# Turning the edge network's output with full transposes, split before the turn instead of after it

## The edit

After the last stage VectorE now writes the biased output twice, in full (`net_full`) and rounded to fp32r into a tile `turned` that was cleared at the start, and subtracts the one from the other into the low part. In `turned` each group g has 128 columns: 32 for each j, of which the first three are the high part, the next three the low part. Four transposes of 128x128 turn it, and each j's six rows come out together. ScalarE copies the rows of j = 0, 1 and VectorE those of j = 2, 3. `rows` and `pick` now have 128 partitions, of which six are in use and the rest are zero. One convolution more of block 1 stands before the turn and one less behind it.

```diff
--- before.py
+++ after.py
@@ -63,8 +63,7 @@
 
 SEG = 3
 NX, N1, NY, NV = 12, 10, 18, 12
-LOW = 32
-PICK_ROWS = LOW + SEG
+PICK_ROWS = 2 * SEG
 
 
 A0, A1, A2, A3, D1, D3, S2, S3 = range(8)
@@ -173,7 +172,7 @@
         self.net = sem("net")
         self.net_vals = sem("net_vals")
         self.flipped = sem("flipped")
-        self.rows_high = sem("rows_high")
+        self.parted = sem("parted")
         self.rows_ready = sem("rows_ready")
 
 
@@ -219,6 +218,7 @@
         bd_cleared = top.enter_context(nc.semaphore("bd_cleared"))
         third_in = top.enter_context(nc.semaphore("third_in"))
         lift2_padded = top.enter_context(nc.semaphore("lift2_padded"))
+        turned_cleared = top.enter_context(nc.semaphore("turned_cleared"))
         roots = top.enter_context(nc.semaphore("roots"))
         prods = top.enter_context(nc.semaphore("prods"))
         x1_columns = nc.dram_tensor("x1_columns", [LEN, TOK], F32, kind="Internal").ap()
@@ -228,12 +228,15 @@
         const = sb("const", [P, CONST_COLS])
         coef = const[:, COEF:IDENT].rearrange("p (w k a) -> p w k a", w=2, k=KT)
         ident = const[:, IDENT:PICK]
-        pick_raw = const[0:PICK_ROWS, PICK:CONST_COLS]
+        pick_raw = const[:, PICK:CONST_COLS]
         ones = sb("ones", [CH, P])
-        pick = sb("pick", [PICK_ROWS, P], F32R)
+        pick = sb("pick", [P, P], F32R)
         zero_raw = sb("zero_raw", [P, 512])
         idle = sb("idle", [P, P])
         warm = sb("warm", [PICK_ROWS, 3])
+        turned = sb("turned", [P, SUBS, P])
+        both_parts = turned[:].rearrange("p g (j c) -> p g j c", j=J)
+        high_part, low_part = both_parts[:, :, :, 0:SEG], both_parts[:, :, :, SEG:2 * SEG]
         style = sb("style", [P, STYLE_COLS])
         modw = style[:, MODW:MODB].rearrange("p (m n) -> p m n", m=PAIRS)
         wio = style[:, WIO:STYLE_COLS].rearrange("p (q k o) -> p q k o", q=BLOCKS, k=KT)
@@ -284,7 +287,7 @@
         taps = sb("taps", [P, WINDOWS, TOK])
         h3 = taps[:, J - 1::J, :]
         res = sb("res", [P, SUBS, LEN])
-        rows = sb("rows", [PICK_ROWS, SUBS, 512], F32R)
+        rows = sb("rows", [P, SUBS, 512], F32R)
         z_hi = sb("z_hi", [P, J, TOK], F32R)
         z_lo = sb("z_lo", [P, J, TOK], F32R)
 
@@ -621,6 +624,7 @@
         n1, nz, nvb = (segments(net_two, n) for n in (N1, NY, NV))
         nz_sum, nvb_sum = (segments(net_sum, n) for n in (NY, NV))
         net_out = net_sum[:, 0:wide * J].rearrange("p (g j s) -> p g j s", g=SUBS, j=J)
+        net_full = net_one[:, 0:wide * J].rearrange("p (g j s) -> p g j s", g=SUBS, j=J)
         net_bank = bank[3]
         net_first, net_even, net_third, net_last = (segments(net_bank, n) for n in (N1, NY // 2, NV, J))
         net_odd = segments(net_bank[:, wide * NY // 2:wide * NY], NY // 2)
@@ -651,9 +655,7 @@
             if stage == 5:
 
                 for g in range(SUBS):
-                    for j in range(J):
-                        last = MM(net_bank[CH * j:CH * j + SEG, g * P:(g + 1) * P], net_out[:, g, j, :], ident,
-                                  start=True, stop=True)
+                    last = nc.tensor.transpose(net_bank[:, g * P:(g + 1) * P], turned[:, g, :], ident)
                 last.then_inc(E.flipped, 1)
 
         def widen(act, L):
@@ -772,28 +774,30 @@
                 dve.wait_ge(E.net, 5)
                 link(V.tensor_tensor(net_out.rearrange("p g j s -> p g s j"), net_last,
                                      tg[:, L, D3, :].unsqueeze(2).unsqueeze(3).to_broadcast([P, SUBS, SEG, J]), ALU.mult))
-                finish(V.tensor_scalar(net_out, net_out, bias[:, L * LAYERS + 3:L * LAYERS + 4], None, ALU.add))
-
-        def edge_rows(j, p0):
-            dst = rows[p0:p0 + SEG].rearrange("s g (b j o) -> s g b j o", b=GB, j=J)[:, :, :, j, :]
-            src = net_bank[CH * j:CH * j + SEG, :].rearrange("s (g b o) -> s g b o", g=SUBS, b=GB)
-            return dst, src
-
-        def rows_high_parts(act, L):
-            act.wait_ge(edge_sems[L].flipped, 1)
+                own_bias = bias[:, L * LAYERS + 3:L * LAYERS + 4]
+                dve.wait_ge(turned_cleared, 1)
+                V.tensor_scalar(net_full, net_out, own_bias, None, ALU.add).then_inc(E.parted, 1)
+                V.tensor_scalar(high_part.bitcast(F32R), net_out, own_bias, None, ALU.add).then_inc(E.parted, 1)
+                dve.wait_ge(E.parted, 2)
+                finish(V.tensor_tensor(low_part, net_full, high_part, ALU.subtract))
+
+        def rows_parts(eng, copy, L, own):
+
+            eng.wait_ge(consts, 1)
+            eng.wait_ge(edge_sems[L].flipped, 1)
             if L == 1:
 
-                act.wait_ge(S.conv_ready, SUBS)
-            for j in range(J):
-                dst, src = edge_rows(j, 0)
-                nc.scalar.activation(dst, src, ACT.Copy).then_inc(edge_sems[L].rows_high, 1)
-
-        def rows_low_parts(dve, L):
-            for j in range(J):
-                dve.wait_ge(edge_sems[L].rows_high, j + 1)
-                high, src = edge_rows(j, 0)
-                dst, _ = edge_rows(j, LOW)
-                V.tensor_tensor(dst, src, high.bitcast(F32), ALU.subtract).then_inc(edge_sems[L].rows_ready, 1)
+                eng.wait_ge(S.conv_ready, SUBS)
+            for j in own:
+                dst = rows[0:PICK_ROWS].rearrange("s g (b j o) -> s g b j o", b=GB, j=J)[:, :, :, j, :]
+                src = net_bank[CH * j:CH * j + PICK_ROWS, :].rearrange("s (g b o) -> s g b o", g=SUBS, b=GB)
+                copy(dst, src).then_inc(edge_sems[L].rows_ready, 1)
+
+        def rows_by_act(act, L):
+            rows_parts(act, lambda dst, src: nc.scalar.activation(dst, src, ACT.Copy), L, (0, 1))
+
+        def rows_by_dve(dve, L):
+            rows_parts(dve, V.tensor_copy, L, (2, 3))
 
 
         def conv_bank(g):
@@ -955,6 +959,7 @@
             def _(pool):
                 G.memset(bd[:], 0.0).then_inc(bd_cleared, 1)
                 G.memset(nx, 0.0).then_inc(ends_cleared, 1)
+                G.memset(turned[:], 0.0).then_inc(turned_cleared, 1)
                 G.memset(seeds[0], 0.0).then_inc(below_seeds, 1)
                 for L in range(BLOCKS):
                     second_lifts(pool, L, Link(pool, sems[L].lift2))
@@ -1173,7 +1178,7 @@
                 act.wait_ge(zeroed, 1)
 
                 for g in range(SUBS):
-                    nc.scalar.activation(rows[:, g, :], zero_raw[0:PICK_ROWS], ACT.Copy)
+                    nc.scalar.activation(rows[:, g, :], zero_raw[:], ACT.Copy)
                 act.wait_ge(const_in, 16)
                 nc.scalar.activation(pick[:], pick_raw, ACT.Copy).then_inc(consts, 1)
                 style_root(act, True)
@@ -1184,7 +1189,7 @@
                 nc.scalar.activation(warm[:, 1:2], zero_raw[0:PICK_ROWS, 0:1], ACT.Silu)
                 for c in range(UBUFS):
                     piece_high(act, c)
-                rows_high_parts(act, 0)
+                rows_by_act(act, 0)
                 z_high_parts(act, 0)
                 for c in range(UBUFS):
                     act.wait_ge(S.piece_lo, c + 1)
@@ -1206,7 +1211,7 @@
                             load_piece(act, n - 1 + RAWS)
                         piece_high(act, n)
                 nc.scalar.activation(warm[:, 2:3], zero_raw[0:PICK_ROWS, 0:1], ACT.Gelu)
-                rows_high_parts(act, 1)
+                rows_by_act(act, 1)
                 z_high_parts(act, 1)
 
                 def activate(h):
@@ -1257,7 +1262,7 @@
                 net_values(dve, 0, link, 3)
                 net_values(dve, 0, link, 4)
                 keep(dve, 1, 4)
-                rows_low_parts(dve, 0)
+                rows_by_dve(dve, 0)
                 z_low_parts(dve, 0)
                 keep(dve, 1, 5)
 
@@ -1306,7 +1311,7 @@
                 turn(SUBS - 1)
                 net_values(dve, 1, link, 3)
                 net_values(dve, 1, link, 4)
-                rows_low_parts(dve, 1)
+                rows_by_dve(dve, 1)
                 z_low_parts(dve, 1)
 
                 def rows_of_heads(q):
@@ -1330,7 +1335,7 @@
 
 
 
-BETWEEN = (1, 2, 3, 3, 1, 5)
+BETWEEN = (1, 2, 3, 3, 2, 4)
 
 WARM_UPS = (6, 3, 5)
 
@@ -1381,7 +1386,7 @@
     const[:, COEF:IDENT] = coef.reshape(P, -1)
     const[:, IDENT:PICK] = np.eye(P, dtype=f)
     pick = const[0:PICK_ROWS, PICK:CONST_COLS]
-    for at in (0, LOW):
+    for at in (0, SEG):
         pick[at, P - 2] = 1
         pick[at + 1, :INNER] = 1
         pick[at + 2, P - 1] = 1
```

## The program it belongs to

```python
def _layer(x, style, w, b, mw, mb, typ):
    s = style @ mw.T + mb
    weight = SCALE * w * s[:, None, :, None]
    demod = lax.rsqrt(jnp.sum(weight * weight, axis=(2, 3)) + EPS)
    weight = weight * demod[:, :, None, None]
    ...   # same: conv; upsample: transposed conv, blur; downsample: blur, strided conv
TYPES = ('same', 'upsample', 'same', 'downsample')
def _cond_ref(x, style, weights, biases, mod_w, mod_b):
    out = x
    for i, typ in enumerate(TYPES):
        out = _layer(out, style, weights[i], biases[i], mod_w[i], mod_b[i], typ)
    return out
...
x = x + _L0_ffn_ref(_L0_cond_ref(x, cond_512, ...), L0_ffn_w_gate_up, L0_ffn_w_down)   # silu(gate) * up, down
x = x + _L1_ffn_ref(_L1_cond_ref(x, cond_512, ...), L1_ffn_up, L1_ffn_down, L1_ffn_perm)  # 16 heads, gelu
```

## The kernel as it stood

| | us |
|---|---|
| time, median of 3 (range) | 186.99 (185.97 to 187.51) |
| span of the profiled execution (slowest of 8 cores, 178.5 to 181.5) | 181.5 |
| PE busy | 170.7 (94%) |
| PE weight loads busy | 134.5 (74%) |
| DVE, ACT, POOL busy | 77.7, 54.0, 72.9 |
| L655, the narrow turning products: 64 records of 128x128 | 272 ns each, overlapping |
| L789, ScalarE's copies of the turned rows, high part: x8 | 4.7, 589 ns each |
| L827, edge products, 35x512: x8 | 389 to 498 ns each, overlapping |

### One profiled run, no edit

One profiled execution on the slowest core, in us unless ns is written; L12 is line 12 of the kernel. 1 busy time (PEld: TensorE's weight loads), 2 busy tenths in 40 slices (PEclk: granted clock), 3 DMA queues, 4 the chain that ended last, 5 costly groups with the idle time before them and its releaser, 6 DMA issues.

```text
span 181.5 us, 2531 instructions; the slowest of 8 cores (178.5 to 181.5 us)
## 1 busy us (share of the span) xinstructions
PE 170.7 (94%) x970; PEld 134.5 (74%) x970; DVE 77.7 (43%) x192; ACT 54.0 (30%) x95; POOL 72.9 (40%) x77
## 2 busy tenths in 40 slices
PE   7699999998999999999999999999999999999980
PEld 6598567987878888888888888887788899765310
DVE  7668899337433223213030303503343583732350
ACT  6232293005404143318131323011200003517540
POOL 4587750099300764481735537940000000260052
PEclk9999999999999999999999999999999999999999
DMA  6599737954389997345040000000023338262023
GB/s 123 170 260 269 274 110 202 215 146 135 81 206 255 244 282 227 77 145 176 3 128 0 0 0 4 0 0 0 0 116 101 103 115 190 78 161 70 0 100 135
DMA packets 15244, 22.24 MB, mean 123 GB/s; under 512 B 1824, under 2 KB 10656, under 8 KB 14976
## 3 DMA queue, kind: packets, MB, share of 16 engines
q1 hardware_dynamic: 12032, 13.49, 28.4%
q10 hardware_dynamic: 2560, 6.49, 12.5%
q0 software_dynamic: 640, 2.10, 3.6%
HBM read 14.99 MB, written 3.15 MB: 100 GB/s over the span
## 4 chain that ended last, share of the span: by engine, by line
PE 78%; DVE 6%; DMA 6%; ACT 4%; issue 2%; SPq 1%; POOLq 1%; POOL 1%; ACTq 0%; DVEq 0%
PE bank L892 14%; PE bank L893 14%; PE bank L891 14%; PE bank L819 8%; PE bank L633 3%; ACT hid L1214 3%; DVE rows L796 3%; PE bank L1138 3%; DMA style<-in_style 2%; PE bank L1123 2%; DMA xin<-x_rows 2%; PE bank L540 2%; PE bank L541 2%; PE bank L827 1%; PE bank L534 1%
## 5 line engine op out<-in xcount | busy, mean ns | idle before, releaser
L887 POOL TENSOR_TENSOR u_lo<-raw,u_hi 128x1024 fp32r<-128x1024 f32 (+1 forms) x11 | 26.5, 2413 | 47.6 <-ACT d_hi L881 36.6
L893 PE MATMUL bank<-z_hi,u_lo 128*128 128x512 f32 (+1 forms) x84 | 32.7, 390 | 0.0
L891 PE MATMUL bank<-z_hi,u_hi 128*128 128x512 f32 (+1 forms) x84 | 32.7, 389 | 0.0
L892 PE MATMUL bank<-z_lo,u_hi 128*128 128x512 f32 (+1 forms) x84 | 32.7, 389 | 0.0
L1270 DVE TENSOR_TENSOR hid<-hid,bank 128x512 f32<-128x512 f32 (+1 forms) x11 | 7.6, 688 | 57.2 <-PE bank L893 57.2
L819 PE MATMUL bank<-taps,xin 128*126 128x128 f32 (+1 forms) x192 | 23.9, 277 | 0.7 <-issue 0.4
L819 PEld LDWEIGHTS bank<-taps,xin 128*126 128x126 f32 (+1 forms) x192 | 22.2, 190 | 2.7 <-issue 2.7
L982 POOL DMA_INDIRECT picked<-x_columns,pcol_i x4 | 4.0, 1006 | 38.4 <-DMA x_columns<-columns 37.6
L892 PEld LDWEIGHTS bank<-z_lo,u_hi 128*128 128x128 f32 (+1 forms) x84 | 15.6, 185 | 3.5
L891 PEld LDWEIGHTS bank<-z_hi,u_hi 128*128 128x128 f32 (+1 forms) x84 | 15.6, 185 | 3.5
L893 PEld LDWEIGHTS bank<-z_hi,u_lo 128*128 128x128 f32 (+1 forms) x84 | 15.6, 185 | 3.5
(11 more groups left out here) (150 smaller groups left out, 238.8 us busy)
## 6 DMA issues: line engine op xcount, KB each, us to landing
raw<-in_gu ACTq DMA_DIRECT2D x7, 512.0 KB, 4.7
raw<-in_dn ACTq DMA_DIRECT2D x7, 256.0 KB, 6.8
raw<-in_gu SPq DMA_DIRECT2D x3, 512.0 KB, 7.8
taps<-taps SPq DMA_DIRECT2D x8, 192.0 KB, 3.5
taps<-taps SPq DMA_DIRECT2D x4, 288.0 KB, 3.7
xin<-in_xc SPq DMA_DIRECT2D x1, 1024.0 KB, 8.2
res<-in_xr SPq DMA_DIRECT2D x1, 1024.0 KB, 7.3
x_rows<-res SPq DMA_DIRECT2D x4, 256.0 KB, 2.7
```

The costliest lines, as they stand in the source:

```text
L887: last = G.tensor_tensor(low, src, high.bitcast(F32), ALU.subtract)
L891: MM(dst, a_hi, b_hi, start=first, stop=False)
L892: MM(dst, a_hi, b_lo, start=False, stop=False)
L893: return MM(dst, a_lo, b_hi, start=False, stop=final)
```

## A guess before measuring

TensorE, busy 94% of the span, was taken as the bound. Gains of 1.2 us in the second block and 1.5 in the first made 2.7, cut to 2.4 for later waits: 184.6 us, range 183.3 to 186.3.

## Measured

The edit saved 0.76% of the run time.

| | before | changed |
|---|---|---|
| time, median of 6 (range), us | 186.93 (185.97 to 187.51) | 185.53 (184.99 to 186.73) |
| ratio, 95% interval | | 0.9924 (0.9895 to 0.9953) |
| span of the profiled execution, us | 181.5 | 184.9 |
| spans of its eight cores, us | 178.5 to 181.5 | 180.7 to 184.9 |

The kernel became 1.4 us faster, 0.8%. The two profiled spans can't be compared as wholes: in the changed kernel's profile all eight cores also ran the feed-forward part at a granted clock of 0.81 for some 20 to 40 us, in that of the kernel before none did. That profile may not show how the kernel before ran when it was timed: its longest span lies 4.5 us and more under each of its measured times (185.97 to 187.51), while in every recorded execution of the other kernels, and of the kernel before on the later chips, that distance was 1.8 to 2.8 us.

The account below looks back on a forecast made before the run.

Parts of the forecast that it names:

- within 1%: Whole kernel: the case that the time changes by no more than 1% either way; chance 0.33.
- faster by over 1%: Whole kernel: the case that the time falls by more than 1%; chance 0.62.
- the first block's split: First block, ahead of the transposes: two more VectorE operations end near 40.2, when TensorE comes free; 0.3 us counted as lost.
- TensorE bounds both stretches: Between edge network and edge products, both blocks: TensorE time is what counts, busy 94% of the span; both lie on the path.
- the 0.84 and 0.23 us waits before the edge products: First and second block: TensorE's waits of 0.84 and 0.23 us go, as ScalarE and VectorE make two copies each, side by side.
- the split is hidden behind the convolution moved in front of it: Second block: two added VectorE operations, about 0.5 us, are hidden by the convolution moved in front, 6 records, 0.7 us.
- the turn: Each block: four full transposes take 0.45 us of TensorE in place of about 1.0 for 16 narrow products; gain 0.55 us.
- the depth of the edge products: Each block: products 128 deep drop the bubbles at four depth changes, 0.1 to 0.15 us each; gain 0.45 us.

## Looking back

### Why the prediction was right in its direction, and what it missed

It forecast a gain of 2.4 us, to 184.6; measured were 1.4 us, 186.93 to 185.53 (ratio 0.9924), inside its range of 183.3 to 186.3. The gain of 0.8% fell into the case "within 1%", to which it gave 0.33, and not into the likelier "faster by over 1%". Two groups of steps missed in opposite directions. That the time lies in the range is partly luck: at the ratio that the same kernel had on another chip (0.9975) it would have been 186.5 us, outside. A "stage" here is the time on TensorE from the last layer of the edge network to the first product of the part that follows (the feed-forward part in the first block, the gather products in the second).

**The main cause of the small gain is a collision in the first block, between the lengthened chain on VectorE and GpSimd.** The split put two more VectorE operations ahead of the turn. Beside a busy GpSimd the three operations took 1.18, 1.30 and 2.29 us there, each ending with the GpSimd operation beside it, where they need 0.25, 0.24 and 0.21 us when GpSimd is silent. TensorE then stood idle for 1.92 us. When only the start of GpSimd's work was moved behind the split, the wait was gone and the time fell to 178.92 us, 0.9781 (0.9739 to 0.9823) of the kernel before; the same move in the kernel before changed nothing (1.0007, 0.9985 to 1.0030). The changed kernel, measured again on another chip, came to 0.9975 (0.9950 to 1.0001): between it and the kernel with the later start lie 3.6 us (give or take 0.9, as they ran on two chips), and the collision eats nearly the whole gain. On one and the same chip the later start brought 182.49 us down to 180.43 even with the narrow turning products put back, which cost 1.25 us by the stages; together 3.3 us.

**Second half of it: the clock.** Behind the 1.92 us of idle time some cores were granted 0.50, the lower level of 1.2 GHz, for two to four us: two of eight in the first profile of the changed kernel, six of eight in the second, and two of eight in that of the kernel with edge products 6 rows deep. Such a core needed 16.34 us for the first block's stage in place of 14.69, where the kernel before needed 14.86, and the slowest core is what is timed. It lost 1.48 us there and gained 1.63 in the second block: a net gain of 0.15 us by these two stages, inside the interval of the 0.43 us measured on the later chip (182.92 to 182.49; 0.0 to 0.9 us). With the wait left in place but filled with idle products, no core fell and the ratio was 0.9895 (0.9852 to 0.9938), 1.5 us better than the plain changed kernel. The Trainium skill, page "TensorE: Matmul & The Clock Gate", section "What's actually happening", has the same two levels and says that the default state is the throttled one and activity releases it; the stretches at 0.50 behind idle time agree, though behind the same 1.92 us the other cores kept 1.00.

**The step that failed** is the one on the first block's split: "two more such operations end near 40.2 ... 0.3 us lost". It saw the 1.18 us of the bias operation beside GpSimd. Even at that price its sum doesn't come out: the bias operation ended at 38.66 in the kernel before, and two more of 1.18 us behind it end at 41.0, 0.8 us behind the 40.2 at which TensorE comes free. And the price isn't a property of the operation: here each ran until the current GpSimd operation ended. GpSimd alternates between 1.27 and 2.35 us, so the third one had to sit out a long one and ended at 39.95 on a core where TensorE was free at 38.09. The loss was 1.9 us, not 0.3, and no term stood for the clock, which took 1.65 us more on the cores that fell.

The Trainium skill, page "GPSIMD Engine Reference", section "Specifications", says that GpSimd shares its SBUF interfaces with VectorE, with contention for VectorE's instructions in a 2-port mode or with two SBUF inputs. The trace agrees for the subtraction, which reads two tensors in SBUF and took 2.29 us in place of 0.21; in which mode the two biased writes ran no run shows. The copies of the turned rows, read from PSUM beside the same GpSimd work, were not held: 1.41 us for two in the first block, and 1.41 in the second, where GpSimd was silent.

**Right:** that TensorE bounds both stretches and that savings there reach the end. The changed kernel with the later start of GpSimd saved 2.16 us in the first block's stage (14.86 to 12.70) and 1.64 in the second's (8.39 to 6.75); their sum, 3.80, is the measured gain of 3.82 us (182.74 to 178.92). Right too that the 0.84 and 0.23 us waits before the edge products would go when each engine has two copies instead of four in alternation; they are gone in every profile with the new copies. In the second block the split is hidden behind the convolution moved in front of it, as forecast (0.25, 0.24 and 0.21 us, no wait). No run varied the copies or that convolution alone.

**Under-sized: the turn and the depth.** The prediction put 0.55 us a block on the turn; putting narrow products back cost 0.50 and 0.75 us. It put 0.45 us a block on the depth of the edge products; with products 6 rows deep the stages grew by 0.78 and 0.60 us (0.65 on the slowest core), and the changed kernel was slightly slower than the one before (1.0036, 1.0002 to 1.0070). In that kernel, as in the kernel before with its 35 rows, 0.36 us pass before the weights of the next convolution are loaded, while behind deep products they are loaded at once. The Trainium skill, page "TensorEngine Tiling (Array Packing)", section "Key Properties", states that a change of the tiling mode drains TensorE. The 0.36 us fit; that this is what the change avoids was not tried apart from the depth itself. Added up for the first block: 0.50 + 0.78 + 0.84 = 2.12 of the 2.16 us seen; for the second: 0.75 + 0.60 + 0.23 = 1.58 of 1.64.

**Open:** on the first chip, that of the 1.4 us, the changed kernel gained 0.8%, on the second 0.2%; the intervals just touch. On the first chip all cores of the changed kernel ran at a granted clock of 0.81 for part of the feed-forward work, on the other two none did in any profiled kernel, the changed one included, and the kernel before took 186.9 there against 182.7 and 182.9. So the change did not bring the 0.81 about by itself. Whether the kernel before ran at 0.81 too when 186.9 us was measured isn't known: its profile shows 1.00, but its longest span (181.5) lies 4.5 to 6.0 us under the measured times, where the distance was 1.8 to 2.8 us in all other recorded executions. Why the gain differed wasn't found.

### What to carry to other kernels

When an operation on VectorE is long only beside GpSimd, see where it ends: if its end follows that of the GpSimd operation, then count one whole GpSimd operation for each further operation in the chain, however small it is (here 1.3 and 2.3 us for two that need 0.24 and 0.21), and keep such a chain from standing ahead of TensorE. Moving the start of GpSimd's work by one semaphore step was worth more (3.6 us) than the change itself as it stood. A wait of two us on TensorE should be priced with the clock that may be lost behind it, and a small product in the midst of full ones with the bubbles on both sides, not by its own duration.

### What the runs showed of the hardware

- Three VectorE operations of 128x48 took 1.18, 1.30 and 2.29 us beside GpSimd and 0.25, 0.24 and 0.21 us without it; two copies of 6x512 from PSUM took 1.41 us with and without it.
- After 1.92 us idle some cores, not all, were granted the 1.2 GHz level for two to four us; it cost such a core 1.65 us. With 16 records of products on zeros in the gap none of eight fell.
- Four transposes of 128x128 in float32 are four records, 0.11 us apart, and hold TensorE for 0.44 to 0.49 us; 32 records of narrow products, four side by side, hold it for 0.98 to 0.99.
- Products 6 rows deep between products 128 deep cost 0.60 to 0.78 us more than products 128 deep in their place, for the two interruptions of a stage.
- One chip granted 0.81 to all its eight cores for parts of the stretch from 57 to 104 us; in the six profiles from two others none did. The Trainium skill, page "TensorE: Matmul & The Clock Gate", section "Seeing it yourself", describes such a third state at 81.2% once three cores of a die run dense products, held while the load lasts. The first chip's profile of the changed kernel agrees in the level but not in the holding: core 0 was back at 1.00 from 86 to 92 us and from 102 us on with TensorE fully busy. The six other profiles, with all eight cores at work, show no 0.81.
